# One graph kernel on one Trainium2 core: register loads taken twenty at a time, tables built in another order, and five transfers issued later

## The chip, the core and the metric

The kernel runs on one core of one Trainium2 chip. The metric is the device time of one execution in microseconds (us); lower is better. TensorE is called PE here, VectorE DVE, ScalarE ACT, GpSimd POOL and SyncE SP. A "q" behind a name (ACTq, SPq) marks what the engine's sequencer does, such as issuing a DMA or loading registers.

## The reference, cut to what matters

There are 3125 nodes with 128 features and 100000 edges, sorted by destination. Two message-passing layers with relation embeddings are added to x, then one attention layer over the same edges:

```python
h = jnp.maximum(_layernorm(x), 0.0)
for W_r, W_sl, W_el in two_layers:
    self_msg = jnp.where(iso_mask[:, None], h @ W_el, h @ W_sl)
    agg = segment_sum((e_h + h[src]) @ W_r, dst)
    h = rrelu(agg * norm + self_msg)
x = x + h
h = jnp.maximum(_layernorm(x), 0.0)
...
e = jnp.exp(scores - m[dst]); attn = e / s[dst]
out = segment_sum(attn[:, None] * v[src], dst) @ Wo + bo
x = x + layernorm(out + h) * gamma + beta
```

## The kernel before, in words

**Stage one, the counts.** The kernel never gathers rows. It builds a matrix of counts ("how many edges go from node s to node d") in the tile `counts`, 27 planes of 125 source nodes or 100 relations each, and later multiplies by it. The 100000 edges are cut into 800 tiles of 125, and these into 200 groups of 4 tiles. 60 batches of 4 groups (the first 20) or 3 groups (the other 40) share a place in a ring of two.

- DVE first turns the edge lists into keys (lines 712 to 737). Line 714 is its first step that needs a table from POOL, and it waits for `tables_done` to reach 1. Line 731 is the first that needs the table `w_c`, ahead of which it waits for `tables_done` to reach 2.
- PE turns the four key arrays (line 961, 16 matmuls for each, with `ident_h`, each after its `nat_done`); ACT and DVE copy them out (lines 1162 and 767). The first batch on DVE (line 829) starts after that.
- For each batch DVE writes one-hot matrices (lines 829 and 835, `ring_ready`). It waits for `ring_free` of the batch two before, which PE signals with the last matmul of a batch.
- For each group PE multiplies one-hots into one of three pairs of PSUM banks (lines 1037 and 1039), then adds the carry of the last column from the group before (line 1047) and signals `summed`.
- For each group ACT copies that carry for the next group (line 1231 up to group 94, line 1233 after it) and then the sums to `counts` (line 1239, signals `put`). PE waits for the carry before line 1047 of the next group, and for `put` of the group three before it.
- Where ACT writes to is not known when the kernel is built. One word for each group lies in the tile `places`, and ACT loads it into a register (line 1215, TENSOR_LOAD): four words ahead of every fourth group. The load stands in ACT's queue ahead of that group's copies.

**Layer one** runs inside the same loop. PE's steps for 13 chunks of 250 nodes ("own", "sum" at line 998, "self", "rest", "agg" at line 1018) are put between the groups by `plan()`, from group 66 on. SP stores each chunk (line 564). From 152 us on SP also saves the first 500 columns of the counts to HBM (line 572, the tensor `first_columns`), moves keys and parts within SBUF (lines 578 and 582), and then goes on with the stores. ACT's step "self" of a chunk (line 1193) waits for the store of the chunk before.

**Layer two** is a loop over the 13 chunks in the order of `ORDER2`. For each chunk PE runs 75 matmuls (line 1071) and the relations (1078), then turns the result of the chunk before (`h3_turn`, line 1084), then runs line 1094 (waits for `chunk`, which DVE signals in line 946 once the store of x2 has landed) and line 1098. DVE finishes the chunk: it adds x (line 927, waits for `x_in`), takes the layer norm, and writes the result into the same buffer `xc` (lines 941 to 944, `h3_ready`). SP issues, for each chunk: the load of x (line 609, which waits until the store of h3 of the chunk before has landed and `h3_turn` has read the buffer), for the first five chunks one fifth of the saved columns back into `counts` (line 612, 125 x 5 x 500 elements of two bytes), the store of x2 (614), and the store of h3 (616). The saved columns are needed only at the chunk 1, eleventh in order (`heads_in`). ACT loads six small tensors at the start of this stage (lines 1287 to 1290), without which PE can't start line 1094.

**The attention** follows from about 517 us and the change doesn't touch it.

Of the kernel before, what the change touches and what calls it, by code (L numbers as in the profile page):

```python
# [49 lines left out]
def first_group(b):  # L50
    return sum(n for n, _ in BATCHES[:b])
# [172 lines left out]
def messages(nc, ctx, T, A, src, dst, rel, x, rel_embed, weights1, weights2, wqk_d, bqk_d, h_dram, h1_dram, heads, x2, h3):  # L224
# [317 lines left out]
    with nc.Block() as block:  # L542

        @block.sync
        def _(sp):
# [59 lines left out]
            for i, c in enumerate(ORDER2[:-1]):  # L605
                if i:
                    sp.wait_ge(L["h3_out"], 16 * i)
                    sp.wait_ge(L["h3_turned"], i)
                sp.dma_start(xc, by_block(x, c)).then_inc(L["x_in"], 16)
                if i < 5:  # L610
                    v = slice(5 * i, 5 * i + 5)
                    sp.dma_start(counts[0:NP, v, 0:HEAD], heads.rearrange("p (j d) -> p j d", d=HEAD)[:, v, :]).then_inc(heads_in, 16)
                sp.wait_ge(L["x2_ready"], i + 1)
                sp.dma_start(by_block(x2, c), tmp).then_inc(L["x2_out"], 16)
                sp.wait_ge(L["h3_ready"], i + 1)
                sp.dma_start(h3[:, c * LB * D:(c + 1) * LB * D], xc.rearrange("p b f -> p (b f)")).then_inc(L["h3_out"], 16)
            sp.wait_ge(L["summed"], CHUNKS)
            sp.wait_ge(L["h3_out"], 16 * LAST)
            for i, (j0, j1) in enumerate(T["h3_pieces"]):
# [9 lines left out]
        def _(pool):  # L629
# [7 lines left out]
            def by_group(tile, values):  # L637

                link(pool.memset(tile, values[-1][1]))
                for (_, v), (g, _) in reversed(list(zip(values, values[1:]))):  # L640
                    link(pool.affine_select(out=tile, in_=tile, compare_op=ALU.is_ge, fill=float(v), base=-g,
                                            pattern=[[1, 2]], channel_multiplier=2))
# [5 lines left out]
            for t, (a, b) in enumerate(LINES):  # L648
# [2 lines left out]
            link(pool.tensor_scalar(starts, starts, 0.0, None, ALU.max))  # L651
            by_group(limit, [(0, float(KEY_AT - SPANS[1])), (KEY_GROUP, float(PART_AT - SPANS[1])), (PART_GROUP, float(N + PAD - SPANS[1]))])
            by_group(room, [(0, float(SPANS[0] - 1)), (ONE_BANK, float(SPANS[1] - 1))])
            pool.memset(power, -0.5).then_inc(tables_done, 1)
            pool.memset(ident_h[:, :], 0.0).then_inc(consts, 1)
            pool.wait_ge(consts, 1)
            pool.affine_select(out=ident_h[:, :], in_=ident_h[:, :], compare_op=ALU.not_equal, fill=1.0, base=0,
                               pattern=[[-1, 128]], channel_multiplier=1).then_inc(consts, 1)
            widths = [(first_group(b), float(w)) for b, (_, w) in enumerate(BATCHES) if b == 0 or w != BATCHES[b - 1][1]]
            by_group(w_c, widths)  # L660
            pool.memset(one, 1.0).then_inc(tables_done, 1)
            pool.iota(iota_f, pattern=[[1, NB * WM + WM % 2]], base=0, channel_multiplier=0).then_inc(iota_done, 1)
            by_group(least, [(0, 0.0)] + [(READY[c], float(LB * NP * (c + 1))) for c in range(CHUNKS - 1)])
            pool.memset(carry[:, 0, :], 0.0).then_inc(carry_ready, 1)
            pool.memset(ones_h, 1.0).then_inc(outside_set, 1)
            pool.memset(T["outside"][:, :], 0.0).then_inc(outside_set, 1)
            pool.wait_ge(tables_done, 1)
            pool.wait_ge(stats_done, NB)
# [32 lines left out]
        def _(dve):  # L701
# [24 lines left out]
            link(dve.tensor_scalar(t_f, src_i, float(-(NP // 2)), 1.0 / NP, ALU.add, ALU.mult))  # L726
            link(dve.tensor_scalar(hi, t_f, ROUND, -ROUND, ALU.add, ALU.add))
            dve.scalar_tensor_tensor(key16[0], hi, float(-NP), src_i, ALU.mult, ALU.add).then_inc(nat_done, 1)
            dve.wait_ge(tables_done, 2)
            for h in range(2):  # L730
                last = dve.scalar_tensor_tensor(halves(key16[1], h), halves(hi, h), w_c[:, h:h + 1], halves(loc, h), ALU.mult, ALU.add)
            last.then_inc(nat_done, 1)
# [9 lines left out]
            def checks():  # L742

                link(dve.scalar_tensor_tensor(junk[:, 1:], dst_i[:, 1:], 0.0, dst_i[:, :-1], ALU.add, ALU.is_lt))
                link(dve.tensor_reduce(bad[:, 0:1], junk[:, 1:], AX.X, ALU.max))
                link(dve.tensor_copy(nx[:, 0:RT - 1], base[:, 1:]))
                link(dve.tensor_copy(nx[:, RT - 1:], nxt_i))
                link(dve.tensor_scalar(bad[:, 1:2], dst_i[:, EDGES - 1:], nx[:, RT - 1:], None, ALU.is_gt))
                at = 2 + 2 * RT
                every = lambda v: v.rearrange("p (c e) -> p c e", e=MOST_STEP)[:, :, 0]  # L750
                link(dve.memset(bad[:, at:at + 1], 0.0))
                dve.wait_ge(dst_2_in, 16)
                link(dve.tensor_tensor(same, every(dst_i[0:ROWS - 2, :]), every(dst_2), ALU.is_equal))
                link(dve.tensor_reduce(bad[0:ROWS - 2, at:at + 1], same, AX.X, ALU.max))
                link(dve.tensor_tensor(nx, nx, tb, ALU.subtract))
                link(dve.tensor_tensor(by_tile(bad[:, 2:2 + RT]), by_tile(nx), over(w_c), ALU.is_ge))
                link(dve.tensor_tensor(bad[:, 2 + RT:2 + 2 * RT], base, tb, ALU.is_lt))
                link(dve.tensor_tensor(bad[:, at + 1:at + 3], by_tile(base)[:, :, 0], limit, ALU.is_gt))
                dve.wait_ge(outside_set, 2)
                link(dve.tensor_tensor(bad[:, at + 3:at + 5], by_tile(base)[:, :, 0], least, ALU.is_lt))  # L760
                link(dve.memset(bad[:, at + 5:], 0.0))
                link(dve.tensor_scalar(bad[0:1, at + 5:], base[0:1, 0:1], 0.0, None, ALU.is_gt))
                dve.tensor_reduce(T["outside"][0:ROWS, :], bad, AX.X, ALU.max).then_inc(outside_ready, 1)
# [186 lines left out]
        def _(pe):  # L950
# [15 lines left out]
            def layer1(kind, c, j):  # L966
# [6 lines left out]
                if kind == "own":  # L973
                    pe.wait_ge(put, 2 * READY[c] if c <= DIRECT else 2 * GROUPS)
                    if c:
                        pe.wait_ge(agg_out, c if c <= DIRECT else DIRECT + 1 if c == LAST else DIRECT)
                    else:
                        pe.wait_ge(outside_set, 2)
                        pe.wait_ge(flagged, 1)
                        pe.wait_ge(rest1[1], 1)  # L980
                    if c == HEAD_CHUNK:
                        pe.wait_ge(parts_moved, 16 * 5)
                    for b in range(nb):
                        for s in range(3):
                            pe.matmul(ps1[:, h_at + b * NP:h_at + (b + 1) * NP], p[:, c * LB + b, s, :], ident_h[0:NP, 0:NP], start=s == 0, stop=s == 2)
                    for b in range(nb):
                        k = c * LB + b
                        for h in range(RH):
                            last = pe.matmul(ps1[0:NP, 2 * h_at + b:2 * h_at + b + 1], counts[0:RL, NB + h, k * NP:(k + 1) * NP], ones_h,
                                             start=h == 0, stop=h == RH - 1)  # L990
                    last.then_inc(own_done, 1)
# [163 lines left out]
        def _(act):  # L1155
# [52 lines left out]
                act.copy(parts_t[:, v, s, :], xs[:, v, :]).then_inc(rounded1[s], 1)  # L1208

            act.wait_ge(words_in, 16)  # L1210
            CHUNK = 4
            for g in range(GROUPS):
                if g % CHUNK == 0:
                    regs = [act.alloc_register(f"place{g + k}") for k in range(CHUNK)]
# [552 lines left out]
```

## Time and profile before

| | us |
|---|---|
| median of 3 runs | 814.05 (813.57 to 814.74) |
| the profiled execution | 814.05 |
| its span in the profile | 812.2 |
| PE busy in it | 720.5 |
| DVE busy | 516.0 |
| ACT busy | 432.1 |
| POOL busy | 249.8 |
| granted PE clock, mean | 0.925 |

The profiled execution took as long as the median of the runs; 1.85 us of it lie outside its span. In the tables of the profile a matmul's busy time is modelled, and register loads aren't counted as busy time of ACT, so that a load shows as idle time ahead of the next copy. The granted clock is 1.00 at 2.4 GHz and 0.50 at 1.2 GHz.

### The profile page before, as it was taken

The page shows a single profiled execution, that of the slowest core. Times are in us where ns is not written, and L with a number is a line of the kernel's source. Part 1 is how long each engine was busy: PE and PEld are TensorE (multiplying, and loading weights), DVE is VectorE, ACT ScalarE, POOL GpSimd, SP SyncE. Part 2 cuts the span into 40 slices and gives each one's busy share as a digit, 9 for nine tenths or more (in the row PEclk, how much of TensorE's full clock was granted, in tenths as well). Part 3 has the DMA queues.
Part 4 walks back from the last instruction along what each step waited for, and adds up shares of the span by engine and source line. Part 5 has one row for each costly group of instructions (what it writes and reads, how often), then busy time and mean ns, then how long its engine had stood idle before and what let it go on. Part 6 is the DMA issues. An engine that isn't in the chain of part 4 may idle for free.

```text
span 812.2 us, 15393 instructions
## 1 busy us (share of the span) xinstructions
PE 720.5 (89%) x5767; PEld 535.5 (66%) x5767; DVE 516.0 (64%) x931; ACT 432.1 (53%) x1085; POOL 249.8 (31%) x273
## 2 busy tenths in 40 slices
PE   5278799798889999988899999889999999999995
PEld 3167688788778888877789999534444444444454
DVE  5999999968668777631323333434575657565667
ACT  0448866566456556562111111377676767767672
POOL 6140020110001112200000000156576766666663
PEclk7555589999989999999999999999999999999997
DMA  4101100133200000011122111120000000000010
GB/s 133 40 2 33 49 2 8 50 104 68 94 9 8 8 8 8 9 63 39 59 83 93 37 40 38 61 74 0 0 13 13 14 13 14 13 13 13 1 26 19
DMA packets 39763, 27.89 MB, mean 34 GB/s; under 512 B 5311, under 2 KB 38163, under 8 KB 39686
## 3 DMA queue, kind: packets, MB, share of 16 engines
q1 hardware_dynamic: 38356, 26.02, 11.0%
q10 hardware_dynamic: 1330, 0.86, 0.4%
q8 instruction: 47, 0.77, 0.4%
q14 instruction: 30, 0.25, 0.1%
HBM read 13.28 MB, written 10.80 MB: 30 GB/s over the span
## 4 chain that ended last, share of the span: by engine, by line
PE 66%; DVE 8%; DMA 7%; ACT 6%; issue 5%; SPq 5%; POOL 2%; ACTq 1%; POOLq 0%; DVEq 0%
PE sums L1466 16%; PE sums L1449 15%; PE sums L998 10%; PE sums L1071 9%; PE sums L1037 6%; DMA first_columns<-counts 2%; SPq L582 2%; SPq L572 2%; ACT counts L1239 2%; DVE work L829 2%; DVE work L835 1%; DMA h_layer_one<-work 1%; DMA work<-in_x 1%; PE sums L1094 1%; PE sums L1005 1%
## 5 line engine op out<-in xcount | busy, mean ns | idle before, releaser
L1545 POOL TENSOR_TENSOR counts<-counts,work 125x500 f32<-125x500 f32 x150 | 165.6, 1104 | 97.0 <-DVE work L1606 89.9
L1037 PE MATMUL sums<-work 125*128 125x196 f16 (+15 forms) x1220 | 157.4, 256 | 20.5 <-DVE work L835 20.3
L1606 DVE SCALAR_TENSOR_TENSOR work<-sums,counts 125x500 f32<-125x500 f32 x150 | 101.7, 678 | 108.5 <-ACT sums L1563 108.5
L1466 PE MATMUL sums<-work 125*128 125x500 f32 (+1 forms) x350 | 158.1, 541 | 8.9 <-DVE work L1606 5.1
L1449 PE MATMUL sums<-work 128*125 128x500 f32 x300 | 150.3, 583 | 0.6 <-ACT work L1300 0.6
L829 DVE TENSOR_TENSOR work<-work,counts 125x3024 f16<-125x3024 f16 (+1 forms) x60 | 114.2, 1904 | 49.1 <-PE sums L1039 45.1
L1558 ACT ACTIVATE sums<-sums,work 125x500 f32<-125x500 f32 (+1 forms) x157 | 102.1, 650 | 76.3 <-PE sums L1449 73.1
L1039 PE MATMUL sums<-work 125*128 125x10 f16 (+15 forms) x800 | 134.0, 196 | 0.0
L1239 ACT CAST counts<-sums 128x364 f32 (+38 forms) x305 | 131.7, 472 | 2.0 <-issue 1.4
L998 PE MATMUL sums<-counts 125*128 125x250 f16 (+1 forms) x975 | 123.6, 273 | 9.7 <-ACT work L1181 9.7
L835 DVE TENSOR_TENSOR work<-work,counts 125x4200 f16<-125x4200 f16 (+15 forms) x120 | 125.4, 1084 | 0.0
L1037 PEld LDWEIGHTS sums<-work 125*128 125x128 f16 x1220 | 100.4, 109 | 23.4 <-DVE work L835 22.4
L1466 PEld LDWEIGHTS sums<-work 125*128 125x128 f32 x350 | 62.6, 190 | 78.9 <-issue 65.5
L1071 PE MATMUL sums<-counts,work 125*128 125x250 f16 (+1 forms) x975 | 102.6, 266 | 1.9 <-issue 1.9
L676 POOL TENSOR_SCALAR work<-work 125x2 f32<-125x2 f32 (+1 forms) x13 | 15.4, 1188 | 285.5 <-ACT work L1181 285.5
L1563 ACT ACTIVATE sums<-sums,work 125x500 f32<-125x500 f32 (+1 forms) x157 | 100.7, 642 | 0.0
L998 PEld LDWEIGHTS sums<-counts 125*128 125x128 bf16 x975 | 86.7, 100 | 20.1 <-ACT work L1181 11.7
L1071 PEld LDWEIGHTS sums<-counts,work 125*128 125x128 bf16 x975 | 91.7, 98 | 10.0 <-issue 2.3
L1449 PEld LDWEIGHTS sums<-work 128*125 128x125 f32 x300 | 54.8, 187 | 64.2 <-issue 63.3
L1039 PEld LDWEIGHTS sums<-work 125*128 125x128 f16 x800 | 82.7, 104 | 0.6
L1233 ACT CAST work<-sums 128x28 f16 x104 | 19.6, 188 | 89.7 <-PE sums L1047 79.0
L1047 PE MATMUL sums<-work,ident_h 128*128 128x14 f16 (+2 forms) x305 | 41.6, 188 | 16.0 <-ACT work L1231 10.9
(177 smaller groups left out, 646.4 us busy)
## 6 DMA issues: line engine op xcount, KB each, us to landing
first_columns<-counts SPq DMA_DIRECT2D x5, 610.4 KB
counts<-first_columns SPq DMA_DIRECT2D x5, 610.4 KB
counts<-counts SPq DMA_DIRECT2D x5, 468.8 KB
counts<-in_x SPq DMA_DIRECT2D x5, 312.5 KB
h_nodes<-counts SPq DMA_DIRECT2D x5, 312.5 KB
work<-in_x SPq DMA_DIRECT2D x12, 125.0 KB
x_after_messages<-work SPq DMA_DIRECT2D x12, 125.0 KB
h_attention<-work SPq DMA_DIRECT2D x12, 125.0 KB
```

Source lines behind the costliest of these rows:

```text
L829: dve.tensor_tensor(lo[:, 0:t * 2 * LO].rearrange("p (t c two) -> p t c two", c=LO // 2, two=2), iota_h[:, None, 0:LO].rearrange("p o (c t ...
L835: last = dve.tensor_tensor(out.rearrange("p t (c two) -> p t c two", two=2), iota_h[:, None, 0:c].rearrange("p o (c two) -> p o c two", tw ...
L998: pe.matmul(ps1[:, 0:w], p[:, j, s, :], counts[0:NP, j, cols], start=j == 0 and s == 0, stop=False)
L1037: pe.matmul(win[:, 0:c, cols], lo[:, k * 2 * LO:k * 2 * LO + 128], m[:, k, h0 * w:(h0 + c) * w].rearrange("p (h d) -> p h d", d=w), start= ...
L1039: last = pe.matmul(win[:, c:, cols], lo[:, (2 * k + 1) * LO:(2 * k + 1) * LO + 128], r[:, k, :].rearrange("p (h d) -> p h d", d=w), start= ...
L1071: last = pe.matmul(ps_g[:, 0:w], parts[:, j, s, :], counts[0:NP, j, cells(c)], start=j == 0 and s == 0, stop=False)
L1239: act.copy(counts[:, h0:h1, bass.ds(at0, c)], buf[:, i, 0:(h1 - h0) * span].rearrange("p (h d) -> p h d", d=span)[:, :, 0:c]).then_inc(put ...
L1449: last = pe.matmul(out[0:NP, :WIDE], qk_t[:, j * NP:(j + 1) * NP], qk_t[:, c * WIDE:(c + 1) * WIDE], start=True, stop=True)
L1466: last = pe.matmul(ps_o[c % 2][:, 0:cols(u) // n], h3[:, j + i, :], pbuf[u % PB][:, i * NP:i * NP + cols(u) // n], start=j + i == 0, stop= ...
L1545: pool.tensor_tensor(a, a, p, ALU.add).then_inc(acc_done, 1)
L1558: act.activation(s, s, ACT.Relu, bias=five, scale=-float(D) ** -0.5).then_inc(limited, 1)
L1606: dve.scalar_tensor_tensor(pbuf[u % PB], ps_s[u % 4][0:NP, 0:WIDE], float(np.exp(-CLIP)), counts[0:NP, j, c * WIDE:(c + 1) * WIDE], ALU.ma ...
```

## The change

Four edits, in three places.

First, ACT's register loads take 20 words where they took 4, so that there are 10 of them, not 50. Second, POOL builds the table `w_c` ahead of the first `tables_done` and `iota_f` right behind it, ahead of `ident_h`; DVE's second wait for the tables goes; the one-element-wide tile `one` is written later, and the two who need it wait for `outside_set` to reach 3. Third, in layer two SP issues each fifth of the saved columns behind the two stores of a chunk, not between the load of x and the stores.

```diff
@@ SP, layer two
                 sp.dma_start(xc, by_block(x, c)).then_inc(L["x_in"], 16)
-                if i < 5:
-                    v = slice(5 * i, 5 * i + 5)
-                    sp.dma_start(counts[0:NP, v, 0:HEAD], heads...[:, v, :]).then_inc(heads_in, 16)
                 sp.wait_ge(L["x2_ready"], i + 1)
                 sp.dma_start(by_block(x2, c), tmp).then_inc(L["x2_out"], 16)
                 sp.wait_ge(L["h3_ready"], i + 1)
                 sp.dma_start(h3[...], xc...).then_inc(L["h3_out"], 16)
+                if i < 5:
+                    v = slice(5 * i, 5 * i + 5)
+                    sp.dma_start(counts[0:NP, v, 0:HEAD], heads...[:, v, :]).then_inc(heads_in, 16)
@@ POOL, start
+            widths = [...]
+            by_group(w_c, widths)
             pool.memset(power, -0.5).then_inc(tables_done, 1)
+            pool.iota(iota_f, ...).then_inc(iota_done, 1)
             pool.memset(ident_h[:, :], 0.0).then_inc(consts, 1)
...
-            widths = [...]
-            by_group(w_c, widths)
-            pool.memset(one, 1.0).then_inc(tables_done, 1)
-            pool.iota(iota_f, ...).then_inc(iota_done, 1)
             by_group(least, ...)
...
             pool.memset(ones_h, 1.0).then_inc(outside_set, 1)
+            pool.memset(one, 1.0).then_inc(outside_set, 1)
@@ DVE, keys
-            dve.wait_ge(tables_done, 2)
@@ DVE (checks) and PE ("own" of chunk 0)
-                wait_ge(outside_set, 2)
+                wait_ge(outside_set, 3)
@@ ACT
-            CHUNK = 4
+            CHUNK = 20
             for g in range(GROUPS):
                 if g % CHUNK == 0:
                     regs = [act.alloc_register(f"place{g + k}") for k in range(CHUNK)]
                     act.reg_load(regs, places[0:1, g:g + CHUNK])
```

POOL's queue at the start of the program, before. `counts 100x2` with AFFINE_SELECT x15 is `w_c`, that with x12 is `least`; the memset of line 654 signals `tables_done` 1, that of line 661 `tables_done` 2:

```order
L654 MEMSET counts 125x1 [waits pool_step]
L655 MEMSET ident_h 128x128
L657 AFFINE_SELECT ident_h<-ident_h 128x128 [waits consts]
L639 MEMSET counts 100x2
L641 AFFINE_SELECT counts<-counts 100x2 [waits pool_step] x15
L661 MEMSET counts 125x1 [waits pool_step]
L662 IOTA counts 128x426
```

And now, where line 656 signals the one `tables_done` that is left:

```order
L639 MEMSET counts 100x2 [waits pool_step]
L641 AFFINE_SELECT counts<-counts 100x2 [waits pool_step] x15
L656 MEMSET counts 125x1 [waits pool_step]
L657 IOTA counts 128x426
L658 MEMSET ident_h 128x128
L660 AFFINE_SELECT ident_h<-ident_h 128x128 [waits consts]
```

The sixteen instructions of `w_c` have moved ahead of the signal for which DVE's line 714 waits.

SP's queue in the first chunk of layer two and at the head of the second, before:

```order
L609 DMA work<-in_x 125x2x128 [waits m_y_done,m_sums_done,put]
L612 DMA counts<-first_columns 125x5x500
L614 DMA x_after_messages<-work 125x2x128 [waits l2_x2_ready]
L616 DMA h_attention<-work 125x256 [waits l2_h3_ready]
L609 DMA work<-in_x 125x2x128 [waits l2_h3_turned,l2_h3_out]
```

And now:

```order
L609 DMA work<-in_x 125x2x128 [waits m_y_done,m_sums_done,put]
L611 DMA x_after_messages<-work 125x2x128 [waits l2_x2_ready]
L613 DMA h_attention<-work 125x256 [waits l2_h3_ready]
L616 DMA counts<-first_columns 125x5x500
L609 DMA work<-in_x 125x2x128 [waits l2_h3_turned,l2_h3_out]
```

The transfer of the saved columns has moved from behind one load of x to ahead of the next.

## Rows read from the trace of the kernel before

**Rows 1.** The page, part 4: the chain that ended last, by engine.

```profile
PE 66%; DVE 8%; DMA 7%; ACT 6%; issue 5%; SPq 5%; POOL 2%; ACTq 1%; POOLq 0%; DVEq 0%
```

**Rows 2.** Stretches: us, busy (x instructions) of PE, PEld, DVE, ACT, POOL; clock, DMA share, GB/s.

```profile
66.00:103.00 37.00, 28.03 (x297) 23.85 (x297) 35.80 (x34) 29.91 (x99) 0.00 (x0) 0.50 0.17 45
103.00:152.00 49.00, 44.75 (x584) 40.35 (x582) 45.84 (x47) 31.36 (x106) 7.55 (x4) 0.96 0.02 5
```

**Rows 3.** Timeline of the start: start, us, engine, line, xcount [idle before <-releaser].

```profile
5.90 7.27 POOL L641 TENSOR_SCALAR_AFFINE_SELECT counts<-counts 100x2 f32<-100x2 f32 x15
...
7.14 0.16 DVE L714 TENSOR_TENSOR counts<-counts 100x2 f32<-100x2 f32 x1
...
13.36 1.39 DVE L731 SCALAR_TENSOR_TENSOR counts<-counts 100x500 f16<-100x500 f32 x2 [0.90 <-POOL counts L661]
...
14.80 5.45 PE L961 MATMUL sums<-ident_h,counts 100*125 100x64 f16 x48 [0.31 <-DVE counts L731]
```

**Rows 4.** The chain at the start: start us, us, what.

```profile
5.90 0.20 POOL counts L641
6.23 0.20 POOL counts L641
```

**Rows 5.** Lines 1215 (all; then 156 to 163 us) and 1280: ns min/median/max, first to last start.

```profile
L1215 ACTq TENSOR_LOAD <-work x50: 895/912/5049, 20.6 to 343.5; - x50
...
L1215 ACTq TENSOR_LOAD <-work x1: 4297/4297/4297, 157.5 to 157.5; - x1
...
L1280 ACTq TENSOR_LOAD <-flag x1: 282/282/282, 379.5 to 379.5; - x1
```

**Rows 6.** Timeline of PE where it waited for ACT's carry.

```profile
162.18 0.23 PE L1047 MATMUL sums<-work,ident_h 128*128 128x14 f16 x2 [2.52 <-ACT work L1233]
```

**Rows 7.** The stretch right behind this wait, columns as in rows 2.

```profile
161.80:165.10 3.30, 2.92 (x27) 2.58 (x28) 0.97 (x2) 1.74 (x7) 0.00 (x0) 0.50 0.34 102
```

**Rows 8.** Timeline of ACT and of DVE around the loads at 52.7 and 70.0 us.

```profile
53.84 0.18 ACT L1231 CAST work<-sums 128x27 f16 x1 [0.85 <-PE sums L1047]
...
55.70 0.19 ACT L1231 CAST work<-sums 128x27 f16 x1 [0.15 <-PE sums L1047]
...
56.20 2.24 DVE L829 TENSOR_TENSOR work<-work,counts 125x4032 f16<-125x4032 f16 x1
...
74.16 2.26 DVE L829 TENSOR_TENSOR work<-work,counts 125x4032 f16<-125x4032 f16 x1 [0.48 <-PE sums L1039]
```

**Rows 9.** Timeline of PE: line 1047 of two groups in a row, later on.

```profile
260.29 0.20 PE L1047 MATMUL sums<-work,ident_h 128*128 128x14 f16 x2
262.11 0.20 PE L1047 MATMUL sums<-work,ident_h 128*128 128x14 f16 x2
```

**Rows 10.** Waits from 221 to 226 us: total us, times, longest.

```profile
ACT work L1193 <- DMA h_layer_one<-work: 1.0, 1, 1.0
```

**Rows 11.** The chain in layer two: start us, us, what (a DMA: issue to landing).

```profile
382.52 6.12 DMA work<-in_L_gnn_bqk
...
399.53 3.56 DMA work<-in_x
...
414.87 7.02 DMA x_after_messages<-work
...
455.29 0.87 PE sums L1094 x4
```

**Rows 12.** Timeline of layer two: PE, then SP, then DVE.

```profile
388.68 1.13 PE L1094 MATMUL sums<-work 128*125 128x256 f32 x4 [3.15 <-DMA work<-in_L_gnn_bqk]
...
395.67 0.26 SPq L616 DMA_DIRECT2D h_attention<-work  x1
...
406.44 0.26 SPq L616 DMA_DIRECT2D h_attention<-work  x1
...
403.18 0.43 DVE L927 TENSOR_TENSOR work<-work 125x256 f32<-125x256 f32 x1 [0.39 <-DMA work<-in_x]
...
410.20 0.06 DVE L946 MEMSET work<- 1x1 f32 x1 [3.79 <-DMA x_after_messages<-work]
```

More of the change, by code:

```diff
@@ L609, in _ @@
                 sp.dma_start(xc, by_block(x, c)).then_inc(L["x_in"], 16)
-                if i < 5:
-                    v = slice(5 * i, 5 * i + 5)
-                    sp.dma_start(counts[0:NP, v, 0:HEAD], heads.rearrange("p (j d) -> p j d", d=HEAD)[:, v, :]).then_inc(heads_in, 16)
                 sp.wait_ge(L["x2_ready"], i + 1)
@@ L616, in _ @@
                 sp.dma_start(h3[:, c * LB * D:(c + 1) * LB * D], xc.rearrange("p b f -> p (b f)")).then_inc(L["h3_out"], 16)
+                if i < 5:
+                    v = slice(5 * i, 5 * i + 5)
+                    sp.dma_start(counts[0:NP, v, 0:HEAD], heads.rearrange("p (j d) -> p j d", d=HEAD)[:, v, :]).then_inc(heads_in, 16)
             sp.wait_ge(L["summed"], CHUNKS)
@@ L653, in _ @@
             by_group(room, [(0, float(SPANS[0] - 1)), (ONE_BANK, float(SPANS[1] - 1))])
+            widths = [(first_group(b), float(w)) for b, (_, w) in enumerate(BATCHES) if b == 0 or w != BATCHES[b - 1][1]]
+            by_group(w_c, widths)
             pool.memset(power, -0.5).then_inc(tables_done, 1)
+            pool.iota(iota_f, pattern=[[1, NB * WM + WM % 2]], base=0, channel_multiplier=0).then_inc(iota_done, 1)
             pool.memset(ident_h[:, :], 0.0).then_inc(consts, 1)
@@ L658, in _ @@
                                pattern=[[-1, 128]], channel_multiplier=1).then_inc(consts, 1)
-            widths = [(first_group(b), float(w)) for b, (_, w) in enumerate(BATCHES) if b == 0 or w != BATCHES[b - 1][1]]
-            by_group(w_c, widths)
-            pool.memset(one, 1.0).then_inc(tables_done, 1)
-            pool.iota(iota_f, pattern=[[1, NB * WM + WM % 2]], base=0, channel_multiplier=0).then_inc(iota_done, 1)
             by_group(least, [(0, 0.0)] + [(READY[c], float(LB * NP * (c + 1))) for c in range(CHUNKS - 1)])
@@ L758, in checks @@
                 link(dve.tensor_tensor(bad[:, at + 1:at + 3], by_tile(base)[:, :, 0], limit, ALU.is_gt))
-                dve.wait_ge(outside_set, 2)
+                dve.wait_ge(outside_set, 3)
                 link(dve.tensor_tensor(bad[:, at + 3:at + 5], by_tile(base)[:, :, 0], least, ALU.is_lt))
@@ L977, in layer1 @@
                     else:
-                        pe.wait_ge(outside_set, 2)
+                        pe.wait_ge(outside_set, 3)
                         pe.wait_ge(flagged, 1)
```

## The prediction, made before the changed kernel was run

> **What bounds the kernel now.** I read the chain that ended last first. It lies on PE for two thirds, and on DVE, ACT, DMA and SP for most of the rest [rows 1], so there is no single bound and each edit has to be costed in its own stretch. The windows tell which engine that is: from 66 to 103 us DVE is busy for 35.8 of 37 us while PE runs at the clock level 0.50 (1.2 GHz); from 103 to 152 us PE is busy for 44.75 of 49 us and DVE for 45.84, at a granted clock of 0.96 [rows 2]. From 152 to about 223 us the chain runs through SP's transfers: ACT's line 1193 waits 1.0 us for the store of a chunk at their end [rows 10]. Then PE binds again, and in layer two it is PE unless a transfer comes late [rows 11, 12]. The sum below is made against the profiled execution, which took 814.05 us, exactly the median.
>
> **The start (POOL and DVE).** Before, DVE's line 714 began at 7.14 us, just after the edges had arrived, and the table `w_c` was built beside it [rows 3]. Now its sixteen instructions stand ahead of the signal. Undisturbed ones follow each other every 0.33 us (5.90, 6.23) [rows 4]; the memset and fifteen of them from about 5.0 us on take 0.25 + 15 x 0.33 = 5.2 us, so the signal comes at 10.3 us and line 714 starts 3.15 us later than before. What is gained: line 731 waited 0.90 us for the table, and PE's last three sets of turns waited 0.31 us for line 731 [rows 3]. After the change PE runs its four sets back to back, so only the 0.31 comes off. The first line 829 stands behind PE's last set: **+2.9 us**. `ident_h` and `iota_f` come later too, but ready at about 12 us, while PE wants `ident_h` now at 15.7 us; `least`, `one` and the carry are wanted after 26 us. Nothing is late there. DVE has hardly any idle time from 66 to 103 us [rows 2], so nothing behind takes the 2.9 us back.
>
> **The register loads (ACT).** Fifty loads of four words took 0.91 us each in the median, and the one-word load of line 1280 took 0.28 us [rows 5]. That is 0.21 us for each further word, so twenty words cost 0.91 + 16 x 0.21 = 4.3 us. The other end is that a load costs 0.91 whatever its length. I take 4.3, since the two rows of the same engine differ by a factor of three for three words. Ten loads of 4.3 us are as much time as fifty of 0.9; the difference is that each is a block of 4.3 us in which ACT hands out neither carry nor PSUM banks.
>
> The trace has such a block: one load took 4.3 us at 157.5 us [rows 5], and PE waited 2.52 us for the carry behind it [rows 6]. Then its clock was granted at 0.50 for the next 3.3 us [rows 7], in which PE did half the work, worth about 1.7 us.
>
> The Trainium skill, "Runtime: NRT & Kernel Launch", section "Instruction fetch mechanics", gives about 200 ns for each register of a TENSOR_LOAD, even in bulk, speaking of loads from HBM. Against it stands "DMA: Bandwidth & Descriptors", section "Latency and other measured facts": a floor of about 600 ns, with fourfold unrolling to amortize it, which speaks for longer loads. By the first, twenty words are an estimate of 4 us and the sum stays; by the second read alone, it would be the case of the flat price below. The slope of rows 5 agrees with the first.
>
> Where the ten loads fall (ahead of groups 0, 20, 40 ... 180):
> - Group 0: under ACT's casts of the keys. Nothing.
> - Group 20, at 52.7 us: ACT's first copy moves from 53.84 to about 57.15 us. The batch's last copy stood at 55.70, and DVE took the freed ring at 56.20 [rows 8], so some 0.6 us are slack: **+2.7**.
> - Group 40, at 70.0 us: DVE's line 829 already waited 0.48 us [rows 8]. The load there took 1.5 us, so 2.8 more, without slack: **+2.8**.
> - Group 60: without the loads ahead of it ACT gets there early, and the block falls into the time in which DVE writes the next batch. Nothing.
> - Groups 80 and 100, at about 118 and 144 us, in the stretch that PE bounds: the price of rows 6 twice, **+5.0**, and the clock of rows 7 once, **+1.7**.
> - Groups 120 and 140 lie under SP's transfers. A wait of PE costs nothing there while the store ends last [rows 10], and the 4.3 us load that is there now goes. Nothing either way; if that cover were gone it would be 2 to 4 us.
> - Groups 160 and 180: carries follow each other every 1.82 us [rows 9], two groups cover 3.6 of the 4.3 us and some 0.6 us of copies: 1.3 and, with longer groups still, 0.5: **+1.8**.
> - The forty loads that go: DVE's idle time from 66 to 103 us is 1.2 us [rows 2] and can't shrink by more: **-1.2**. Between 103 and 152 us a load of 0.9 us hides under a group of PE.
>
> The loads together: 2.7 + 2.8 + 5.0 + 1.7 + 1.8 - 1.2 = **+12.8 us**. At half the price per word (2.6 us a load) the blocks cost 1.0 + 1.1 + 1.6 and nothing later, so +2.5 in all.
>
> **The saved columns (SP, layer two).** Two effects of opposite sign.
>
> First, the gain: in chunk 0 this transfer of 610 KB (125 x 5 x 500 x 2 bytes) was on its way while ACT's six small loads wanted to land. The last that PE needs, issued at 382.52, took 6.12 us [rows 11], and PE's line 1094 started at 388.68 after 3.15 us of idle time [rows 12]. Without it in the way I expect a landing 3 us after its issue, near 385.7: **-2.9 us**.
>
> Second, the loss. The queue serves in order: the store of x2 that was issued behind the columns took 7.02 us to land, where the load of x issued ahead of them took 3.56 [rows 11]. Now the next load of x stands behind them, and DVE can't finish the chunk without it. Count from P, the start of line 1094 in chunk 0. The store of h3 is issued at P + 7.0 (395.67 against 388.68) [rows 11, 12]. After it come the columns and x. Columns and one tensor of 125 KB together took 7.1 us from landing to landing (x at 399.53 + 3.56 = 403.09, x2 at 410.20), and 7.5 us in the next chunk (x2 issued 0.5 us after x landed, plus 7.02) [rows 11, 12]. With 2.6 us for the store of h3 itself x lands 9.8 us after that store is issued. From there to the next store of h3 it is 3.26 us (403.18 to 406.44) [rows 12]. One round takes 13.1 us. PE's own round is about 11 us, so its slack of some 3.8 us is used up after two chunks, and then it waits for `h3_ready`. Five rounds end at P + 7.0 + 65.5, and PE's line 1094 of chunk 6 starts 0.35 later, at P + 72.85. Before, it was 455.29 - 388.68 = P + 66.6 [rows 11]. That is **+6.2 us**. The end of the bounds: 12.4 a round gives +2.7, 14 a round +10.7. What it takes away, the late store of x2 (DVE's line 946 at 410.20 waited 3.79 us [rows 12]), is in the 66.6. Together: **+3.3 us**, between 0 and +8.
>
> **The sum:** 2.9 + 12.8 + 3.3 = +19.0; 814.05 + 19.0 = **833.0 us**.
>
> **The rivals.**
> - *The load's price is flat.* For it: one instruction, one trip. Against: 0.28 against 0.91 [rows 5]. Then the loads give -1.2, and the time is 814.05 + 2.9 - 1.2 + 3.3 = 819.0.
> - *The load of x isn't held up behind the columns*, as they are done before it is wanted. For it: they are issued 3 to 4 us earlier than x, while `h3_turn` still holds the buffer. Against: the 7.1 and 7.5 us. Then layer two gives -2.9 and another -1.2 from the stores that come in time: 833.0 - 3.3 - 4.1 = 825.6.
> - *Faster: the loads that go are on the path.* Place: ACT's queue from 152 to 223 us, where the 4.3 and 5.05 us loads made PE wait some 2.5 us each, with 1.7 us of clock. Price: 6.7 us back, with the 1.2 from before 7.9, so 814.05 + 2.9 + 3.3 - 7.9 = 812.3. It decides only if a load of twenty stays under about 1.8 us (then groups 20 and 40 have cover) and if SP's transfers don't end last; rows 10 say that they do by 1.0 us.
>
> **How the numbers follow.** The case of 833.0 gets 0.64 (by itself 824 to 843, with half the price per word at its lower end), 825.6 gets 0.15, 819.0 gets 0.11, the faster one 0.06; 0.04 is for sums that come out near zero. What a measurement can tell from no change is about 0.2%, 1.6 us. So faster 0.07, same 0.04, slower 0.89. The range goes from 820 to 843: it takes in the second rival and the bounds of both unknown prices, and leaves out the flat price and the faster case.
>
> **What would show it.** In the profile after: line 714 at 10.3 us and the first 829 at 23.4; ten loads on line 1215 with a median near 4.3 us; waits of PE's line 1047 of 2 to 3 us near groups 80 and 100, perhaps with the clock at 0.50 behind them; DVE's line 829 waiting behind groups 20 and 40; line 1094 of chunk 0 without a wait of 3 us, and DVE's line 927 waiting 2 us and more for `in_x` in chunks 1 to 5, with PE's line 1084 behind it. The forecast is wrong most of all if the median of the loads is under 2 us.

## The result: 27 us slower, and where the profile after shows them

The changed kernel takes 841.1 us (median of 4 runs, 837.35 to 843.52) against 813.81 us before: a ratio of 1.033, with a 95% interval of 1.0284 to 1.0376. The forecast was 833.0, in a range of 820 to 843. The profiled execution took 839.33 us with a span of 836.7, so 24.5 us of the difference can be followed in the two spans.

The page of the changed kernel, part 4, answers to [rows 1]. All line numbers from 609 on differ a little: line 828 is what 829 was, 1214 what 1215 was, 1093 what 1094 was.

```profile
PE 60%; DMA 10%; DVE 9%; issue 8%; ACT 7%; SPq 3%; ACTq 2%; POOL 1%; POOLq 0%; DVEq 0%
```

PE's share of the chain has fallen from 66% to 60%; DMA, "issue" and ACTq have grown. The engines do the same work as before (PE busy 722.0 us where it was 720.5, DVE 516.0 in both), so nearly all of the added time is waiting.

The start, in the timeline of the changed kernel (start us, us, engine, line, and in brackets the idle time before and what ended it); it answers to [rows 3]:

```profile
10.15 0.10 POOL L656 MEMSET counts<- 125x1 f32 x1
...
10.36 0.16 DVE L714 TENSOR_TENSOR counts<-counts 100x2 f32<-100x2 f32 x1 [2.85 <-POOL counts L656]
...
15.82 7.01 PE L960 MATMUL sums<-ident_h,counts 100*125 100x64 f16 x64 [10.84 <-DVE counts L728]
...
23.14 2.26 DVE L828 TENSOR_TENSOR work<-work,counts 125x4032 f16<-125x4032 f16 x1 [1.72 <-ACT counts L1161]
```

POOL's signal came at 10.15 us, DVE's first table step 3.22 us later than before, PE's sets of turns ran back to back, and the first one-hot started at 23.14 where it was 20.56: 2.58 us.

The register loads of the changed kernel, all of them and then those ahead of groups 20, 40, 60, 80 and 140 (ns min/median/max, first to last start), which answer to [rows 5]:

```profile
L1214 ACTq TENSOR_LOAD <-work x10: 4250/4346/7509, 23.2 to 321.9; - x10
...
L1214 ACTq TENSOR_LOAD <-work x1: 4280/4280/4280, 55.3 to 55.3; - x1
...
L1214 ACTq TENSOR_LOAD <-work x1: 6531/6531/6531, 75.1 to 75.1; - x1
...
L1214 ACTq TENSOR_LOAD <-work x1: 6467/6467/6467, 100.5 to 100.5; - x1
...
L1214 ACTq TENSOR_LOAD <-work x1: 4282/4282/4282, 127.7 to 127.7; - x1
...
L1214 ACTq TENSOR_LOAD <-work x1: 7509/7509/7509, 231.3 to 231.3; - x1
```

And who stood behind the blocks of groups 20, 40 and 80, in the timeline of the changed kernel; the rows answer to [rows 6] and [rows 8]:

```profile
61.33 2.26 DVE L828 TENSOR_TENSOR work<-work,counts 125x4032 f16<-125x4032 f16 x1 [2.48 <-PE sums L1038]
...
84.35 2.26 DVE L828 TENSOR_TENSOR work<-work,counts 125x4032 f16<-125x4032 f16 x1 [5.51 <-PE sums L1038]
...
132.37 0.20 PE L1046 MATMUL sums<-work,ident_h 128*128 128x27 f16 x1 [3.09 <-ACT work L1230]
```

DVE waited 2.48 us behind group 20 and 5.51 us behind group 40, PE 3.09 us behind group 80. Behind that last wait PE's clock was granted at half; the window (columns as in rows 2) shows 3.4 us at 0.50:

```profile
133.60:137.00 3.40, 3.40 (x18) 2.47 (x17) 2.85 (x3) 0.70 (x2) 0.00 (x0) 0.50 0.00 0
```

Layer two, first PE in the timeline, where line 1093 of chunk 0 now waits 0.34 us and not 3.15 (answers to [rows 12]):

```profile
403.17 1.10 PE L1093 MATMUL sums<-work 128*125 128x256 f32 x4 [0.34 <-ACT work L1305]
```

Then the chain of the changed kernel, which no longer runs through PE but round a loop of two transfers and DVE (a DMA: issue to landing); it answers to [rows 11]:

```profile
413.99 6.27 DMA work<-in_x
...
423.61 3.45 DMA h_attention<-work
...
427.08 6.68 DMA work<-in_x
...
437.11 3.40 DMA h_attention<-work
...
440.53 7.19 DMA work<-in_x
```

From one store of h3 to the next it is 437.11 - 423.61 = 13.50 us. In this loop DVE waits for x and PE for DVE, whose result line 1083 turns; first DVE, then PE, in the timeline:

```profile
433.85 0.43 DVE L926 TENSOR_TENSOR work<-work 125x256 f32<-125x256 f32 x1 [5.69 <-DMA work<-in_x]
...
437.14 0.33 PE L1083 MATMUL sums<-work 125*128 125x125 f32 x1 [1.63 <-DVE work L942]
```

The ledger, from the starts of the same instruction in the two traces (after minus before):

| place | shift, us | step |
|---|---|---|
| first one-hot of batch 0 | +2.58 | start +2.58 |
| batch 7 (behind group 20) | +5.13 | +2.55 |
| batch 12 (behind group 40) | +10.19 | +5.06 |
| batches 16, 17, 19 (loads that went, group 60) | +9.38, +10.45, +9.34 | -0.85 in all |
| batch 23 (behind group 80, with its clock) | +14.01 | +4.67 |
| SP's first save of columns (behind group 100) | +16.51 | +2.50 |
| batch 45 (after SP's transfers) | +14.88 | -1.63 |
| batch 59 (behind groups 160 and 180) | +17.48 | +2.60 |
| PE's line 1094 / 1093, chunk 0 | +14.49 | -2.99 |
| the same, chunk 6 | +23.29 | +8.80 |
| the same, chunk 7 | +24.93 | +1.64 |
| end of the span | +24.5 | -0.4 |

### The profile page after: what moved, and what is told of

The parts are those of the page before. It is cut to its first block, busy times and chain, and to the rows that moved or that the text cites. A ratio compares the mean times of both kernels' runs of the same rounds, so it can differ in the third digit from the quotient of the medians.

```text
span 836.7 us, 15353 instructions
## 1 busy us (share of the span) xinstructions
PE 722.0 (86%) x5767; PEld 537.5 (64%) x5767; DVE 516.0 (62%) x931; ACT 431.7 (52%) x1085; POOL 248.3 (30%) x273
## 4 chain that ended last, share of the span: by engine, by line
PE 60%; DMA 10%; DVE 9%; issue 8%; ACT 7%; SPq 3%; ACTq 2%; POOL 1%; POOLq 0%; DVEq 0%
PE sums L1465 15%; PE sums L1448 15%; PE sums L997 9%; PE sums L1070 6%; PE sums L1036 6%; DMA work<-in_x 4%; DMA first_columns<-counts 2%; ACT counts L1238 2%; DMA h_attention<-work 2%; SPq L572 2%; DVE work L834 2%; DVE work L828 2%; ACTq L1214 1%; PE sums L1017 1%; PE sums L1004 1%
## 5 line engine op out<-in xcount | busy, mean ns | idle before, releaser
L1036 PE MATMUL sums<-work 125*128 125x196 f16 (+15 forms) x1220 | 155.6, 255 | 24.6 <-DVE work L834 24.5
L997 PE MATMUL sums<-counts 125*128 125x250 f16 (+1 forms) x975 | 119.6, 267 | 9.5 <-ACT work L1180 9.5
L1465 PEld LDWEIGHTS sums<-work 125*128 125x128 f32 x350 | 63.1, 192 | 78.0 <-issue 65.5
L676 POOL TENSOR_SCALAR work<-work 125x2 f32<-125x2 f32 (+1 forms) x13 | 12.0, 920 | 302.1 <-ACT work L1180 302.1
L1070 PEld LDWEIGHTS sums<-counts,work 125*128 125x128 bf16 x975 | 91.6, 98 | 10.1 <-issue 2.4
L997 PEld LDWEIGHTS sums<-counts 125*128 125x128 bf16 x975 | 85.0, 98 | 18.1 <-ACT work L1180 11.2
```

The costliest lines, as they stand in the source:

```text
L997: pe.matmul(ps1[:, 0:w], p[:, j, s, :], counts[0:NP, j, cols], start=j == 0 and s == 0, stop=False)
L1036: pe.matmul(win[:, 0:c, cols], lo[:, k * 2 * LO:k * 2 * LO + 128], m[:, k, h0 * w:(h0 + c) * w].rearrange("p (h d) -> p h d", d=w), start= ...
L1070: last = pe.matmul(ps_g[:, 0:w], parts[:, j, s, :], counts[0:NP, j, cells(c)], start=j == 0 and s == 0, stop=False)
L1465: last = pe.matmul(ps_o[c % 2][:, 0:cols(u) // n], h3[:, j + i, :], pbuf[u % PB][:, i * NP:i * NP + cols(u) // n], start=j + i == 0, stop= ...
```

## The experiments

Each run is compared with runs of the kernel before on the same chip. Those runs had medians of 813.36 us in the first series (runs 1 to 4), 814.77 in the second (5, 6, 8, 10) and 814.40 in the third (9, 11, 12, 13); there is no run 7. Differences from the kernel before are from the median of the own series. The changed kernel itself was measured beside another series of runs, whose kernel before took 813.81 us. So a difference between a run and the changed kernel is uncertain by at least half a microsecond: runs 1, 2 and 3 are 19.0, 5.3 and 3.8 us below its 841.1 us, and 18.6, 4.9 and 3.4 us if each is taken from its own kernel before.

### First series: one edit undone, or one alone

**Run 1, loads of four again.**

```diff
 (changed kernel)
-            CHUNK = 20
+            CHUNK = 4
```

> The changed kernel with one edit undone: ACT's register loads take four words again; POOL's order and the late columns stay. Theory A (a load costs about 0.21 us a word and each load of twenty is a block of 4.3 to 7.5 us behind which PE and DVE stand): the ledger of the two traces gives the loads 14.7 us, so 841.1 - 14.7 = 826 us (823 to 828), line 829 at the start still 2.6 us late, and rounds of 13.5 us in the first chunks of layer two. Rival B (most of the time went with PE's clock and the columns, the blocks hide under DVE's backlog): over 833 us. Loads: fifty, median 0.91 us.

Measured: 822.07 us (821.12 to 823.39), ratio 1.0094 (1.0064 to 1.0124), +8.7 us against before; 19.0 us less than the changed kernel (18.6 from the own series). The loads are fifty again:

```profile
L1214 ACTq TENSOR_LOAD <-work x50: 896/912/4258, 23.1 to 345.2; - x50
```

Theory A's side, and past its range: the loads are worth more than the 14.7 us that the ledger gave them. In its chain x lands 6.35 to 7.19 us after its issue, as in the changed kernel.

**Run 2, the columns back ahead of the stores.**

```diff
 (changed kernel)
                 sp.dma_start(xc, by_block(x, c)).then_inc(L["x_in"], 16)
+                if i < 5: ... heads_in
...
                 sp.dma_start(h3[...], xc...).then_inc(L["h3_out"], 16)
-                if i < 5: ... heads_in
```

> The changed kernel with one edit undone: the saved columns are issued between the load of x and the stores again. Theory A (x stands in the queue behind the columns, 13.5 us a round, against which stands the 2.8 us that PE no longer waits for the weights): 7.6 us come back, 841.1 - 7.6 = 833.5 us (831 to 836), PE's line 1094 of chunk 0 waits about 3 us again and the next ones come every 11 us. Rival B (the loss in layer two is the DMA engines' load, whatever the order): within 2 us of 841.

Measured: 835.76 us (833.39 to 837.39), ratio 1.0239 (1.0189 to 1.0289), +22.4 us; 5.3 us less than the changed kernel (4.9 from the own series): theory A and within its range, though less than 7.6. From chunk 3 on the rounds are 10.9 to 11.3 us. Part of the gain was held back in the profiled execution, the slowest of the four: behind its wait of 2.53 us for the weights, PE ran at 0.50 for 3.4 us from 410.5 us on, and chunk 0 took 12.25 us where it takes 10.6 in the kernel before.

**Run 3, POOL's old order.**

```diff
 (changed kernel)
-            widths = [...]
-            by_group(w_c, widths)
             pool.memset(power, -0.5).then_inc(tables_done, 1)
-            pool.iota(iota_f, ...)
             (ident_h)
+            widths = [...]
+            by_group(w_c, widths)
+            pool.memset(one, 1.0).then_inc(tables_done, 1)
+            pool.iota(iota_f, ...)
```

> The changed kernel with one edit undone: POOL builds the table of widths behind its first signal and the identity again. Theory A (DVE's first table step waits 3.2 us for sixteen small instructions of POOL, PE's turning gives 0.6 back): 841.1 - 2.6 = 838.5 us (836 to 840). Rival B (later waits absorb it, since each block of twenty words comes at its own time): same as the changed kernel, 841.

Measured: 837.28 us (834.39 to 841.12), ratio 1.0283 (1.0228 to 1.0338), +23.9 us: theory A, within its range. The first one-hot starts at 20.80 us, and the run is 3.8 us faster than the changed kernel by medians. The runs of either scatter over 6 us, so this comparison alone can't tell 2.6 from 3.8; runs 2 and 4, of the same series, differ by the start alone, and by 3.4 us.

**Run 4, long loads alone.**

```diff
 (kernel before)
-            CHUNK = 4
+            CHUNK = 20
```

> The kernel before with one edit alone: register loads of twenty words. Theory A: 813.8 + 14.7 = 828.5 us (826 to 831), ten loads with a median of 4.3 us, and waits of DVE behind groups 20 and 40 of 2.5 and 5 us. Rival B (the loads hurt only together with the later start): under 822 us.

Measured: 832.35 us (829.38 to 835.05), ratio 1.0206 (1.0149 to 1.0263), +19.0 us, about what run 1 took off, and above theory A's range of 826 to 831. Its loads, and DVE behind groups 20 and 40:

```profile
L1215 ACTq TENSOR_LOAD <-work x10: 4267/4366/6560, 20.9 to 319.9; - x10
```

```profile
59.04 2.26 DVE L829 TENSOR_TENSOR work<-work,counts 125x4032 f16<-125x4032 f16 x1 [2.54 <-PE sums L1039]
...
82.09 2.26 DVE L829 TENSOR_TENSOR work<-work,counts 125x4032 f16<-125x4032 f16 x1 [5.55 <-PE sums L1039]
```

The waits are those of the changed kernel (2.48 and 5.51), without its later start: rival B falls. The three edits add: 19.0 (run 4), 3.4 (run 2 less run 4) and 4.9 (run 3 less run 4) make 27.3, and the changed kernel is 27.3 us slower than its own kernel before.

Run 4's trace tells where its 18.2 us lie (its span is 830.4 us, that of the kernel before 812.2). SP's first load of x in layer two comes 15.2 us late (394.15 against 378.96), and that much was lost where the register loads are. The other 3.0 us come after the last of them. Chunk 0 accounts for 1.65, where PE ran at clock 0.50 behind its wait for the weights, and 1.4 lie in the attention, around a stretch at 0.50 from 541.7 us on. Both stretches last 3.4 us, and the trace of the kernel before has neither:

```profile
405.20:408.60 3.40, 3.40 (x22) 2.64 (x20) 2.78 (x11) 0.71 (x3) 0.00 (x0) 0.50 0.00 0
541.70:545.10 3.40, 3.40 (x6) 1.33 (x5) 0.00 (x0) 0.00 (x0) 0.89 (x1) 0.50 0.33 126
```

### Second series: the price of a word, and the columns

**Runs 5 and 6, loads of two and of one.**

```diff
 (kernel before)
-            CHUNK = 4
+            CHUNK = 2     (run 5; run 6: CHUNK = 1)
```

> The kernel before with register loads of two words, a hundred of them. Theory A (0.21 us for each word behind a first of 0.28, and what costs time is the block, not the sum): median of the loads 0.49 us, and the time 811 to 813 us, as DVE's waits of 0.48 and 0.72 us behind the loads of four near 70 and 89 us shrink. Rival B (a fixed cost for each load of about 0.9 us): 100 loads take 90 us of ACT, and the time is over 820 us.

> The kernel before with register loads of one word, two hundred of them. Theory A: median 0.28 us, 56 us in all against 46 us for loads of four, spread evenly, so 811 to 815 us. Rival B (a fixed cost for each load of about 0.9 us): 180 us of ACT, over 860 us. Rival C (each load also costs ACT's queue a bubble that the load of four hides): 816 to 825 us.

Measured: loads of two 814.64 us, ratio 0.9993 (0.9978 to 1.0008), no difference, where theory A had 811 to 813; loads of one 812.25 us, ratio 0.9972 (0.9955 to 0.9988), 2.5 us faster and in theory A's range, so that rival C falls. The loads of run 5:

```profile
L1215 ACTq TENSOR_LOAD <-work x100: 480/489/2526, 20.7 to 346.4; - x100
```

Those of run 6:

```profile
L1215 ACTq TENSOR_LOAD <-work x200: 271/278/2152, 20.8 to 350.1; - x100
```

Rival B's fixed cost for each load falls: 0.278, 0.489, 0.912 and 4.35 us for one, two, four and twenty words are 0.21 us for each word after the first. In run 5's trace PE's line 1094 of chunk 0 starts 1.8 us ahead of the kernel before, about what theory A has, but its wait for the weights was followed by 3.4 us at clock 0.50, and by chunk 1 the lead was 0.14 us. That is one execution; why loads of one gain 2.5 us by medians and loads of two nothing isn't shown.

**Run 8, the columns in nine pieces.**

```diff
 (kernel before)
-                if i < 5:
-                    v = slice(5 * i, 5 * i + 5)
+                if 1 <= i < 10:
+                    v = slice(3 * i - 3, min(3 * i, NB))
...
-                    pe.wait_ge(heads_in, 16 * 5)
+                    pe.wait_ge(heads_in, 16 * 9)
```

> The kernel before, with the saved columns in their old place in the queue (between the load of x and the stores), but in nine pieces of three planes from chunk 1 on, none in chunk 0. Theory A (in chunk 0 they hold up the weights by 3 us; a piece ahead of the store of x2 costs nothing while the store still lands in time): line 1094 of chunk 0 waits 0.4 us where it waited 3.15, and 813.4 - 2.8 - 0.5 = 810 us. Rival B (the wait of chunk 0 moves to a later chunk, as some transfer must carry the columns): 813.

Measured: 813.01 us (808.4 to 816.1), ratio 0.9978 (0.9958 to 0.9998). The time is rival B's, and theory A's 810 is missed, but both have a part. PE's line 1094 of chunk 0 started 4.2 us early and that of chunk 9 5.5 us early, but that of chunk 10 only 0.8: the wait had moved to the chunk that reads the columns. From the waits of run 8 between 480 and 500 us (total us, times, longest):

```profile
PE sums L1062 <- DMA counts<-first_columns: 2.9, 1, 2.9
```

**Run 10, the columns on ACT's queue.** ACT issues them once x of the same chunk has landed.

```diff
 (kernel before, ACT, end of each chunk of layer two; SP's own issue taken out)
+                if i < 5:
+                    act.wait_ge(L["x_in"], 16 * (i + 1))
+                    v = slice(5 * i, 5 * i + 5)
+                    act.dma_start(counts[0:NP, v, 0:HEAD], heads...[:, v, :]).then_inc(heads_in, 16)
```

> The kernel before, with the saved columns issued on ACT's queue behind its work of chunks 0 to 4 and not on SP's: late as in the changed kernel, but not ahead of the load of x in the same queue. Theory A (order within the queue is what costs): rounds of 11 us, no wait of DVE for x of more than 2 us, and 809.5 to 811.5 us. Rival B (the transfers share the DMA engines, and x waits for the columns on any queue): rounds of 12 us and more in chunks 1 to 5, 814 to 819 us.

Measured: 820.05 us (819.24 to 820.62), ratio 1.0063 (1.0048 to 1.0079), +5.3 us. Theory A falls: rounds were 13.1 to 13.7 us in chunks 1 to 4 though nothing stood ahead of x in its queue. Its chain:

```profile
403.25 7.66 DMA h_attention<-work
...
410.93 3.14 DMA work<-in_x
```

x itself lands after 3.14 us; the columns, issued at 399.93, had landed at 410.73, just before it was issued. Now it is the store of h3 that takes 7.66 us beside them, where it takes 3.4 to 3.5 in the changed kernel, and the next load of x waits for that store. So the order in one queue isn't needed for the loss. The changed kernel shows it too: the store of h3 stands ahead of the columns there, and still takes 3.45 us, where the first one of the kernel before, with nothing behind it for 3.9 us, took 2.6 (395.67 to 398.26). Store of h3, load of x and DVE's 3.3 us follow each other in a loop, and in runs 9 and 10 the columns lengthen the loop where they run beside one of the two transfers. That only what runs under DVE's part is free follows from the loop, and no run tried it. Rival B had the time somewhat short (814 to 819) and the place wrong: x didn't wait for the columns, the store did.

### Third series: the columns alone, and the better version

**Run 9, late columns alone** (the first hunk of the change, on the kernel before).

> The kernel before with the late columns alone. Theory A (columns, x and DVE's chunk end form one loop, 13.6 us a round in chunks 1 to 5, against 2.8 us from the weights): as in the trace of the run with short loads, PE's line 1094 of chunk 6 about 9 us late against chunk 0, and 813.4 to 814.5 plus 4.9 to 6.5, so 818.5 to 821 us. Rival B (the price of the late columns depends on the later start of the whole): 814 to 816 us.

Measured: 819.3 us (815.11 to 822.8), ratio 1.0058 (1.0041 to 1.0075), +4.9 us, theory A, within its range. In its trace chunk 0 is 3.35 us early against the end of layer one, and chunk 6 is 8.9 us later than that. Its chain has the same loop:

```profile
403.84 3.46 DMA h_attention<-work
407.32 6.75 DMA work<-in_x
```

**Run 11, the columns in eight pieces.**

```diff
 (kernel before)
-                if i < 5:
-                    v = slice(5 * i, 5 * i + 5)
+                if 1 <= i < 9:
+                    v = slice(3 * i - 3, 3 * i if i < 8 else NB)
...
-                    pe.wait_ge(heads_in, 16 * 5)
+                    pe.wait_ge(heads_in, 16 * 8)
```

> The kernel before with the columns in their old place in the queue, but in eight pieces, in chunks 1 to 8. In nine pieces the chunks up to the ninth came 4.3 us earlier (5.5 less the 1.2 from ahead of layer two), and the tenth gave it back: PE's first step of the chunk that reads the columns waited 2.9 us for the last piece, with a stretch at clock 0.50 behind. Theory A: with the last piece one chunk earlier that wait goes, and 4.3 us stay: 809 to 810.5 us. Rival B (the pieces still in the queue take it back elsewhere): 812 to 814 us.

Measured: 809.27 us (808.19 to 810.35), ratio 0.9939 (0.9922 to 0.9956), 5.1 us faster than before. Theory A. The wait for the weights is 0.23 us; the lead is 3.7 us at chunk 0, 5.0 at chunk 6, and holds to the last chunk:

```profile
384.97 1.10 PE L1094 MATMUL sums<-work 128*125 128x256 f32 x4 [0.23 <-ACT work L1306]
```

**Run 12, eight pieces and loads of one word** (runs 11 and 6 together).

> Both edits that helped: columns in eight pieces in chunks 1 to 8, and register loads of one word. Theory A (they lie in different stages and add): 1 to 2.5 us less than with the columns alone, 806.5 to 809 us. Rival B (the loads' gain was noise, within 0.3%): the same as with the columns alone.

Measured: 806.46 us (805.07 to 807.27), ratio 0.9901 (0.9882 to 0.9919). It is 7.9 us faster than the kernel before and 34.6 us faster than the changed one: 5.1 (run 11) and 2.5 (run 6) make 7.6, so the two add. Against run 11 the loads of one give 2.8 us, and no execution of the one reaches into the spread of the other (at most 807.27 here, at least 808.19 there), so rival B falls.

**Run 13, loads of eight.**

```diff
 (kernel before)
-            CHUNK = 4
+            CHUNK = 8
```

> The kernel before with register loads of eight words, 25 of them. Theory A (0.91 + 4 x 0.21 = 1.75 us a load; a block costs what it exceeds the cover of some 1.8 us, which batches of DVE and two groups of PE give): median 1.75 us, and 813 to 817 us. Rival B (the price of a block grows in proportion, 19 us for twenty words, so 5 for eight): 818 to 820 us.

Measured: 823.09 us (817.81 to 823.8), ratio 1.0092 (1.0067 to 1.0117), +8.7 us: nearer to rival B, above both ranges. The duration is as expected, the cover isn't. Its loads, all and the one at 70.2 us:

```profile
L1215 ACTq TENSOR_LOAD <-work x25: 1734/1765/7919, 20.7 to 341.4; - x25
...
L1215 ACTq TENSOR_LOAD <-work x1: 3811/3811/3811, 70.2 to 70.2; - x1
```

And who waited behind that one and behind an undisturbed one at 114 us, in its timeline:

```profile
76.66 2.26 DVE L829 TENSOR_TENSOR work<-work,counts 125x4032 f16<-125x4032 f16 x1 [2.76 <-PE sums L1039]
...
116.22 0.20 PE L1047 MATMUL sums<-work,ident_h 128*128 128x27 f16 x1 [0.57 <-ACT work L1231]
```

An undisturbed load of 1.75 us already costs PE 0.4 to 0.6 us in the stretch that PE bounds, so the cover there is 1.2 to 1.3 us, not 1.8. It differs by stretch: loads of 1.75 us cost nothing up to batch 11 (47.3, 56.0 and 63.1 us) nor behind batch 44, where the run stays 8.4 us late to the end of stage one. Some 2 of these 8.4 us came in the stretch that PE bounds (batches 20 to 29). The disturbed load at 70.2 us alone gave 2.3, and between batches 29 and 44, where loads took 5.6, 7.9 and 3.2 us, another 2.5 were added; so the larger part came where loads were disturbed.

## Why the prediction was right, and where its terms were off

**Way and main cause.** Slower, and mostly by the register loads: right, shown by runs 1 and 4. By the forecast the loads were 12.8 of 19.0 us, by the runs 19.0 of 27.3.

**Duration of a load.** Forecast 4.3 us from the one-word and the four-word load; the median is 4.35, and runs 5, 6 and 13 lie on the same line (0.49, 0.28, 1.77 us). With the rule of the Trainium skill on about 200 ns a register ("Runtime: NRT & Kernel Launch", "Instruction fetch mechanics") the trace agrees: 0.21 us for each further word here, from SBUF. The floor of about 600 ns that the prediction set against it doesn't show on ACT: one word took 0.28 us (run 6).

**Where the blocks cost.** Group 20 was forecast at +2.7 and gave +2.55. Group 40 was forecast at +2.8 and gave +5.06. This is the term that was most undersized: the load there took 6.5 us, not 4.3, and the four-word load at the same place had already shown it with 1.5 us instead of 0.9, which the prediction named and then didn't carry over. The delay isn't in proportion to the length, though: at this place the load took 0.6 us more than usual with four words, 2.1 with eight (run 13) and 2.2 with twenty. That a store of SP begins just there was to be foreseen from the program: SP's line 560 stores h in five parts, and each waits for one of ACT's steps, of groups 38, 43, 48, 53 and 58. So the first and the last store start as the loads ahead of groups 40 and 60 do. Group 60, forecast at nothing, took 6.5 us as well and gave +1.07 (batches 16 to 17); 1.11 of it were gone by batch 19. Group 80 gave +4.67 with its clock where 2.5 and, for one of the two groups, 1.7 were forecast; group 100 gave +2.50, as forecast, but by luck: PE waited 1.68 us there and not 2.5, and its clock was at 0.50 from 164.3 us for 6.8 us, where the forecast had the clock once for both groups. Both together are 7.2 against 6.7. The stretch under SP's transfers came out at -1.6 against nothing, groups 160 and 180 at +2.6 against +1.8. The ledger has 14.7 us for the loads (from +2.58 to +17.48, less 0.2 by the end of layer one), run 4's trace 15.2, and the medians 18.6 to 19.0. The difference is time after the last load: in run 4's trace it is 3.0 us and lies around two stretches of half clock. The loads don't reach there, and whether they bring these stretches on or an execution has them by chance isn't settled.

**The loads that went.** Forecast -1.2, bounded by DVE's idle time; -0.85 in the ledger with group 60's block inside. That is the size forecast, though what made it up wasn't taken apart.

**The start.** Forecast +2.9, +2.58 in the trace, 3.4 and 3.8 by medians. DVE's first table step came when forecast (10.36 against 10.3 us), the first one-hot at 23.14 against 23.4.

**The columns.** The gain of chunk 0 was forecast as 2.9 us; it was 17.24 (the shift at the end of layer one) - 14.49 = 2.75, and 3.35 in run 9. The round was forecast as 13.1 us and was 13.5 to 14.0, since x took 6.7 to 7.2 us from an issue 3.4 us behind the store of h3, 10.1 to 10.6 us together, where 9.8 were taken. The part of it that was too small is the store of h3: 2.6 us, what it takes alone, where it took 3.4 to 3.5 beside the columns. Chunk 6 was 8.8 us late against 6.2 forecast. PE ran at clock 0.50 for 3.4 us from 451.0 and again from 478.3 us; the second stretch lies where the further 1.64 us came. By medians the whole edit is +4.9 us (run 9) against +3.3. The reason given, that the queue serves in order and x stands behind the columns, fits the 6.3 to 7.2 us of x, but it is the step of the mechanism that the runs don't bear out as stated: in run 10, with the columns on another queue, as much time is lost at the store.

**The rivals.** The flat price is refuted by four lengths. That x isn't held up is refuted by its 6.27 to 7.19 us. That the loads that go are on the path no run tried by itself; the nearest is run 6, where shorter loads gain 2.5 us. The threshold of 1.8 us that this rival named was too high for the stretch that PE bounds, where run 13 puts it near 1.3.

**The range.** The lower end of the main case was given as 824 us, with half the price per word; by the prediction's own terms that is 814.05 + 2.9 + 2.5 + 3.3 = 822.8. The measured 841.1 lies 1.9 us under the upper end.

## What to carry to other kernels

A load of registers has a price per word, and it is a block: an in-order engine that others wait for should take few words at a time, and the length of the block be held against the shortest cover (one or two groups of the engine behind it), not against its sum over the kernel. A bulk transfer that nobody wants soon is best cut into pieces that are over before the next wanted transfer matters (run 11), and it shouldn't start while another stage's first operands are landing. When a signal stands for several tables, give each consumer the one that it needs.

## What the runs showed of the hardware that was not expected

**Loads beside SP's DMAs can be slow.** The same TENSOR_LOAD takes 0.91 us undisturbed, but 4.3 us at 157.5 us, when SP was issuing the saves of the columns; in the changed kernel the twenty-word loads at 75.1, 100.5 and 231.3 us took 6.5, 6.5 and 7.5 us and not 4.3. The first two began as SP issued the first and the last of its five stores of h (75.15 and 100.69 us), each issue 0.25 to 0.28 us long and its transfer 5 us; the timeline merges the five:

```profile
75.15 25.79 SPq L560 DMA_DIRECT2D h_nodes<-counts  x5
```

The other seven lay within 4.25 to 4.51 us. Being beside a transfer or an issue isn't enough. The load at 194.9 us took 4.39 us while the last save of the columns was still landing, and in the kernel before two loads took their usual 0.91 us while SP was in the middle of issuing these saves (its row is 155.44 to 173.76 us):

```profile
L1215 ACTq TENSOR_LOAD <-work x2: 909/914/919, 166.8 to 172.2; - x2
...
155.44 18.32 SPq L572 DMA_DIRECT2D first_columns<-counts  x3
```

What decides between the two isn't shown, and no run moved a DMA away from a load to see.

**The clock before 100 us doesn't matter here.** The granted clock from 20 to 103 us was 0.50 in the kernel before and 1.00 in run 9, with the same code there. The windows of run 9, to be held against rows 2:

```profile
66.00:103.00 37.00, 27.02 (x300) 22.72 (x297) 35.80 (x33) 30.64 (x103) 0.00 (x0) 1.00 0.17 45
```

DVE is busy for the same 35.80 us, and its batches start within 0.2 us of the same times up to batch 18. A mean clock that is higher (0.973 in the changed kernel against 0.925) says nothing of the time.

**A wait of some 3 us can cost half as much again.** Behind PE's wait for the weights the clock stayed at 1.00 in the kernel before (3.15 us) and in run 6 (2.81), and fell to 0.50 for 3.4 us in runs 2, 4, 5 and 13 (2.53 to 3.83), where chunk 0 took 1.65 us more than in the kernel before. The length of the wait doesn't tell the two apart.
